# A transformer block with a gated state update: the gate products split into three rounded products, on one core

## The edit

The gate weights are split once, early in the run, into a rounded high part, which stays where the weights are, and a rounded low part, which goes to DRAM and is loaded again for each batch (three loads of 512 KB) into the buffer of the feed-forward's high features when these are done. ScalarE writes ps_n and in_n twice, rounded and plain, VectorE subtracts one from the other, and computes r * ps_n twice and its low part. Each float32 gate product becomes three rounded ones. In `rb` both blocks of r now end together. The feed-forward's unrounded features go through `x_ln`, the buffer of the first norm's rows, and no longer through `hT_a`; so the next batch's values (Pv) may come after the feed-forward, and stand beside the route step, while the load of the next rows (Nload_p) waits for the feed-forward. The list of steps is in another order.

```diff
-        w_u = sb("w_u", [P, 2 * NF, D])
-        w_r = sb("w_r", [P, 2 * NF, D])
-        w_n = sb("w_n", [P, 2 * NF, D])
...
+        w_u, w_u_hi = sb_over("w_u", [P, 2 * NF, D], f32, "w_u_hi", [P, 2 * NF, D], f32r)
+        w_r, w_r_hi = sb_over("w_r", [P, 2 * NF, D], f32, "w_r_hi", [P, 2 * NF, D], f32r)
+        w_n, w_n_hi = sb_over("w_n", [P, 2 * NF, D], f32, "w_n_hi", [P, 2 * NF, D], f32r)
+        GATES = ((w_r, w_r_hi), (w_u, w_u_hi), (w_n, w_n_hi))
...
-        hidden_sb = hT_a
...
+        hidden_sb = x_ln.rearrange("p (f u) d -> p f (u d)", f=NF)
         psnT = hT_a
-        hT = sb("hT", [P, NF, T])
+        hT, rp_lo = sb_over("hT", [P, NF, T], f32, "rp_lo", [P, NF, T], f32r)
...
+        w_lo = [gT_hi[:, 2 * k:2 * k + 2, :].rearrange("p a (c n) -> p (a c) n", n=D) for k in range(3)]
+        rp_hi = gT_hi[:, 6:8, :]
+        psn_hi, psn_lo, inn_hi, inn_lo = (gT_lo[:, 2 * k:2 * k + 2, :] for k in range(4))
...
+        first_hi = [gT_lo[:, 2 * k:2 * k + 2, :].rearrange("p a (c n) -> p (a c) n", n=D) for k in range(3)]
+        first_lo = [part.rearrange("p a (c n) -> p (a c) n", n=D)
+                    for part in (h3_parts[:, 0], h3_parts[:, 1], gT_lo[:, 6:8, :])]
...
+        d_w = nc.dram_tensor("d_w", [3, P, 2 * NF, D], f32, kind="Internal").ap()
...
-            "Ast.0 Ahide.0 Aload_ctx Bproj.0 Nload_p Ast.1 Ahide.1 Bln2_stat.0 Bproj.1 Fnew Bln2_stat.1 Apv.0 "
...
-            "Pmax.1 Apv.14 Ahide.15 Bbias_c Bln3_norm Apv.15 Anorm.3 Btable_gelu Pv.0 Bln3T Pmax.2 Pmax.3 Pv.1 "
-            "Bff1.0 Bff1.1 Pmax.4 Pstack1 Pmax.5 Bff1.2 Bff1.3 Bpsn_rstd Pmax.6 Pmax.7 Bff1.4 Bff1.5 Pmax.8 Pmax.9 "
-            "Bff1.6 Bff1.7 Pmax.10 Btable_exp Bff2.0 Pmax.11 Bpsn_stat.0 Pmax.12 Bff2.1 Pmax.13 Pmax.14 Bff2.2 "
-            "Pmax.15 Pmax.16 Bpsn_stat.1 Bpsn_stat.2 Bff2.3 Bpsn_stat.3 Bpsn_norm BxT Broute Btok Pmax.17 Pmax.18 "
-            "BrouteT Pmax.19 Binn_stat.0 Binn_norm BpsnT Brouted Bra.0 Pmax.20 Bra.1 Pmax.21 Binn_rstd BinnT Brb.0 "
-            "Brb.1 Psplit ActxT Nln1_stat.0 Bu.0 Nln1_stat.1 Bu.1 Aload_x Nln1_stat.2 Nln1_stat.3 Nln1_norm Pnegm "
-            "Bn.0 Bn.1 Ak2 Abias_a Nln1_rstd Aready ")
...
+            "Aprepare.1 Ast.15 Ahide.15 Apv.14 Bbias_c Bln3_norm Apv.15 Btable_gelu Anorm.3 Bln3T Pmax.2 Pmax.3 "
+            "Bff1.0 Bff1.1 Pmax.4 Pmax.5 Bff1.2 Bff1.3 Pmax.6 Pmax.7 Bff1.4 Bff1.5 Pmax.8 Bff1.6 Bff1.7 Pmax.9 "
+            "Pmax.10 Bff2.0 Pmax.11 Pmax.12 Bff2.1 Pmax.13 Pmax.14 Bpsn_rstd Bpsn_stat.0 Bff2.2 Pmax.15 Pmax.16 "
+            "Btable_exp Bff2.3 Bpsn_stat.1 Nload_p Bpsn_stat.2 Bpsn_stat.3 Bgates_lows BxT Pv.0 Bpsn_norm Broute "
+            "Pmax.17 Pv.1 Btok Pmax.18 Pmax.19 BrouteT BpsnT Bpsn_low Brouted Bra.0 Binn_stat.0 Binn_norm Pmax.20 "
+            "Bra.1 Binn_low Binn_rstd Pmax.21 BinnT Brb.0 Psplit Brb.1 Aload_x Abias_a Nln1_stat.0 ActxT "
+            "Nln1_stat.1 Bu.0 Pnegm Nln1_stat.2 Bu.1 Nln1_stat.3 Aready Nln1_norm Bn.0 Bn.1 Nln1_rstd Ak2 ")
...
-            + steps_of("Pstack0") + attend(8, 16) + maxes(0, 2) + attend(16, 18) + steps_of("Pstack1 Aprepare.1 Pv.0 Pv.1") + maxes(2, NMAX)
+            + steps_of("Pstack0") + attend(8, 16) + maxes(0, 2) + attend(16, 18) + steps_of("Pstack1 Aprepare.1 Pv.0 Pv.1") + steps_of("Asplit_gates") + maxes(2, NMAX)
...
                 sp.wait_ge(S["h1"], n("h1", b, 0))
+                if now.phase in ("fill2", "loop"):
+                    sp.wait_ge(S["gelu_lo"], n("gelu_lo", now.batch("B"), NFF))
                 sp.dma_start(x_ln[:, :, :], x_v[b[0] + b[1]]).then_inc(S["x_in"], 16)
...
+            def gates_lows_out(b, _):
+                for k in range(3):
+                    sp.wait_ge(gates_lo, k + 1)
+                    sp.dma_start(d_w[k], first_lo[k].bitcast(f32)).then_inc(gates_out, 16)
+            def gates_lows(b, _):
+                if now.phase == "fill2":
+                    sp.wait_ge(gates_out, 48)
+                sp.wait_ge(S["x3_done"], n("x3_done", b, NT))
+                for k in range(3):
+                    sp.dma_start(w_lo[k].bitcast(f32), d_w[k]).then_inc(S[f"w_lo_in{k}"], 16)
...
+            def gates_low(b, _):
+                for k, (w, _hi) in enumerate(GATES):
+                    pool.wait_ge(gates_hi, k + 1)
+                    pool.tensor_tensor(first_lo[k], w[:, :, :], first_hi[k].bitcast(f32), ALU.subtract)\
+                        .then_inc(gates_lo, 1)
...
+            def turned_parts(use, dst, dst_hi, name, gain, bias):
+                def step(b, _):
+                    for f in range(NF):
+                        ps = full(act, now, (use, f))
+                        for to, done in ((dst_hi, f"{name}_hi_done"), (dst, f"{name}_done")):
+                            act.activation(to[:, f, :], ps[:, :], ACT.Identity, scale=col(gain, f), bias=col(bias, f))\
+                               .then_inc(S[done], 1)
+                return step
+            def gates_high(b, _):
+                act.wait_ge(prepared, N_PREPARED)
+                for k, (w, _hi) in enumerate(GATES):
+                    act.activation(first_hi[k], w[:, :, :], ACT.Copy).then_inc(gates_hi, 1)
+                for k, (_w, hi) in enumerate(GATES):
+                    act.wait_ge(gates_lo, k + 1)
+                    act.activation(hi[:, :, :], first_hi[k].bitcast(f32), ACT.Copy).then_inc(gates_hi, 1)
...
+                dve.scalar_tensor_tensor(out=rp_hi[:, f, :], in0=t_r[:, f, :], scalar=1.0, in1=psnT[:, f, :],
+                                         op0=ALU.add, op1=ALU.mult).then_inc(S["rp_hi_done"], 1)
+                dve.wait_ge(S["rp_hi_done"], n("rp_hi_done", b, f + 1))
                 dve.scalar_tensor_tensor(out=t_r[:, f, :], in0=t_r[:, f, :], scalar=1.0, in1=psnT[:, f, :],
                                          op0=ALU.add, op1=ALU.mult).then_inc(S["rp_done"], 1)
+                dve.wait_ge(S["rp_done"], n("rp_done", b, f + 1))
+                dve.tensor_tensor(rp_lo[:, f, :], t_r[:, f, :], rp_hi[:, f, :].bitcast(f32), ALU.subtract)\
+                   .then_inc(S["rp_lo_done"], 1)
...
+            def low_of(name, src, hi, lo):
+                def step(b, _):
+                    for f in range(NF):
+                        dve.wait_ge(S[f"{name}_done"], n(f"{name}_done", b, f + 1))
+                        dve.tensor_tensor(lo[:, f, :], src[:, f, :], hi[:, f, :].bitcast(f32), ALU.subtract)\
+                           .then_inc(S[f"{name}_lo_done"], 1)
+                return step
...
-            def gate(use, w, first, first_ready, kts, starts=True, ends=True):
+            STATE, INPUT, RESET = ("psn", psn_hi, psn_lo, 0), ("inn", inn_hi, inn_lo, NF), ("rp", rp_hi, rp_lo, 0)
+            def by_high(b, ps, k, part, f, first, start):
+                name, hi, _, row = part
+                for kt in range(NF):
+                    if first:
+                        pe.wait_ge(S[f"{name}_hi_done"], n(f"{name}_hi_done", b, kt + 1))
+                    pe.matmul(ps[:, :], GATES[k][1][:, row + kt, f * P:f * P + P], hi[:, kt, :], start=start and kt == 0,
+                              stop=False)
+                    if first and kt == 0:
+                        pe.wait_ge(S[f"w_lo_in{k}"], n(f"w_lo_in{k}", b, 16))
+                    pe.matmul(ps[:, :], w_lo[k][:, row + kt, f * P:f * P + P], hi[:, kt, :], start=False, stop=False)
+            def by_low(b, ps, k, part, f, first, stop):
+                name, _, lo, row = part
+                for kt in range(NF):
+                    if first:
+                        pe.wait_ge(S[f"{name}_lo_done"], n(f"{name}_lo_done", b, kt + 1))
+                    last = pe.matmul(ps[:, :], GATES[k][1][:, row + kt, f * P:f * P + P], lo[:, kt, :], start=False,
+                                     stop=stop and kt == NF - 1)
+                return last
+            def reset_state(b, f):
+                ps = free(pe, now, b, ("r", f))
+                by_high(b, ps, 0, STATE, f, f == 0, True)
+                by_low(b, ps, 0, STATE, f, f == 0, False)
+            def reset_input(b, f):
+                tiles = [TILES[ring][k] for ring, k, _, _ in (PLACE[now.phase, ("r", g)] for g in range(2))]
+                by_high(b, tiles[f], 0, INPUT, f, f == 0, False)
+                for g in range(2 if f else 0):
+                    by_low(b, tiles[g], 0, INPUT, g, g == 0, True).then_inc(filled(now, ("r", g)), 1)
+            def gate(use, k, parts):
                 def step(b, f):
-                    ring, k, _, _ = PLACE[now.phase, (use, f)]
-                    ps = free(pe, now, b, (use, f)) if starts else TILES[ring][k]
-                    for kt in kts:
-                        rhs, ready, c = ((first, first_ready, kt + 1) if kt < NF else (hT, "inn_done", kt - NF + 1))
-                        if f == 0:
-                            pe.wait_ge(S[ready], n(ready, b, c))
-                        last = pe.matmul(ps[:, :], w[:, kt, f * P:f * P + P], rhs[:, kt % NF, :],
```

(31 more changed lines are left out.)

## What the kernel has to compute

```python
x = x + self_attention(ln(x), causal, 16 heads)            # -> ln1, q, k, v, proj
x = x + cross_attention(ln(x), ctx)                        # -> ln2, q2, k2, v2, proj2
x = x + gelu(ln(x) @ Wff1 + bff1) @ Wff2 + bff2            # -> ln3, ff1, ff2
tok    = ctx @ W_proj + b_proj
routed = softmax(x @ tok.T / 16) @ tok                     # -> route
ps_n, in_n = ln(x), ln(routed)                             # -> psn, inn
u = sigmoid([ps_n, in_n] @ W_u + b_u)                      # W_u, W_r, W_n: 512 x 256
r = sigmoid([ps_n, in_n] @ W_r + b_r)
c = tanh([r * ps_n, in_n] @ W_n + b_n)
out = ln((1 - u) * x + u * c)
```

## Where the time went without the edit

| | |
|---|---|
| time, median of 3 | 2273.91 us |
| profiled execution, time | 2272.39 us |
| profiled execution, span | 2270.6 us |
| TensorE matmul, busy | 2111.8 us (93%) |
| VectorE, busy | 1433.7 us (63%) |
| ScalarE, busy | 991.0 us (44%) |
| GpSimd, busy | 512.9 us (23%) |
| TensorE's share of the chain that ended last | 81% |
| mean granted TensorE clock | 0.972 |

### One profiled run, no edit

The page is one execution under the profiler, slowest core; times in us unless marked ns, Lnnn a source line. Parts: engine busy times, 40 slices in busy tenths (PEclk is TensorE's granted clock), DMA queues, the critical chain, the costliest instruction groups (busy, mean ns, idle before and its releaser), DMA issues.

```text
span 2270.6 us, 33143 instructions
## 1 busy us (share of the span) xinstructions
PE 2111.8 (93%) x12897; PEld 1276.3 (56%) x12897; DVE 1433.7 (63%) x2828; ACT 991.0 (44%) x1555; POOL 512.9 (23%) x719
## 2 busy tenths in 40 slices
PE   4789999999999999999999999999999999999996
PEld 2345647556565755646565564656556475656563
DVE  4375757666675767667576666757666675755443
ACT  1325354452535445254544525454453545445232
POOL 1112131321412132131212213121221412123111
PEclk8669999999999999999999999999999999999998
DMA  6413021030301103031120302112030210200000
GB/s 179 136 31 100 13 75 50 13 103 13 101 21 66 55 18 103 13 95 28 54 62 22 103 13 90 33 49 67 22 103 13 85 37 31 75 13 10 10 10 10
DMA packets 82459, 120.47 MB, mean 53 GB/s; under 512 B 15360, under 2 KB 38080, under 8 KB 82304
## 3 DMA queue, kind: packets, MB, share of 16 engines
q1 hardware_dynamic: 80000, 109.96, 16.1%
q0 software_dynamic: 2304, 8.39, 1.1%
HBM read 75.32 MB, written 41.94 MB: 52 GB/s over the span
## 4 chain that ended last, share of the span: by engine, by line
PE 81%; DVE 10%; ACT 4%; issue 2%; POOL 1%; SPq 1%; DMA 1%; DVEq 0%; ACTq 0%; POOLq 0%
PE bank L1324 11%; PE bank L1084 8%; PE acc L1205 6%; PE bank L1257 6%; PE bank L1244 5%; PE wide L1146 5%; PE wide L1193 5%; PE bank L1072 4%; PE bank L1272 3%; PE wide L1216 3%; PE bank L1167 3%; PE bank L1276 3%; PE bank L1262 3%; PE bank L1273 3%; PE bank L1093 2%
## 5 line engine op out<-in xcount | busy, mean ns | idle before, releaser
L742 ACT ACTIVATE probs<-wide 128x1024 f32<-128x1024 f32 (+2 forms) x384 | 321.3, 882 | 258.8 <-PE wide L1193 211.5
L907 DVE TENSOR_REDUCE negm<-wide 128x2 f32<-128x768 f32 (+3 forms) x352 | 381.6, 1119 | 45.8 <-PE wide L1154 43.7
L619 POOL TENSOR_TENSOR rstd<-ve,neg_half 128x4 f32<-128x4 f32 x96 | 97.5, 1016 | 1064.6 <-DVE ve L864 1064.6
L650 POOL TENSOR_SCALAR_AFFINE_SELECT probs<-probs 128x512 f32<-128x512 f32 x256 | 166.3, 652 | 627.9 <-ACT probs L742 627.3
L1146 PE MATMUL wide<-k_st,q_st 48*128 48x128 f32 (+3 forms) x1024 | 184.4, 406 | 25.4 <-DVE negm L907 12.5
L1205 PE MATMUL acc<-probs,v_sa 128*32 128x512 f32 (+3 forms) x2048 | 187.8, 449 | 2.9 <-POOL probs L650 2.8
L1193 PE MATMUL wide<-q_st,k_st 50*128 50x512 f32 (+3 forms) x1024 | 169.8, 378 | 19.9 <-ACT probs L742 11.4
L1193 PEld LDWEIGHTS wide<-q_st,k_st 50*128 50x128 f32 x1024 | 96.3, 189 | 121.1 <-ACT probs L742 50.7
L889 DVE TENSOR_TENSOR parts<-bank,parts 128x512 fp32r<-128x512 f32 x64 | 44.2, 692 | 173.5 <-ACT parts L693 171.3
L1272 PE MATMUL bank<-wff_hi,gT_hi 128*128 128x256 f32 x512 | 149.2, 291 | 0.0
L1146 PEld LDWEIGHTS wide<-k_st,q_st 48*128 48x128 f32 x1024 | 95.8, 198 | 93.7 <-issue 54.9
(11 more groups left out here) (166 smaller groups left out, 4225.1 us busy)
## 6 DMA issues: line engine op xcount, KB each, us to landing
q_st<-d_q SPq DMA_DIRECT2D x192, 128.0 KB, 3.1
k_st<-d_k SPq DMA_DIRECT2D x192, 128.0 KB, 3.4
d_q<-parts SPq DMA_DIRECT2D x64, 256.0 KB, 2.6
d_k<-parts SPq DMA_DIRECT2D x64, 256.0 KB, 2.0
x_ln<-in_x_dram SPq DMA_DIRECT2D x16, 512.0 KB, 3.9
xs<-in_x_dram SPq DMA_DIRECT2D x16, 512.0 KB, 3.9
out_dram<-gates POOLq DMA_DIRECT2D x16, 512.0 KB, 3.5
gates<-in_L_xattn_Wff_dram SPq DMA_DIRECT2D x2, 1024.0 KB, 6.7
```

The costliest lines, as they stand in the source:

```text
L650: pool.affine_select(out=block, in_=block, compare_op=ALU.is_ge, fill=0.0, base=0, pattern=[[0, HG], [1, P]], channel_multiplier=-1).then_ ...
L742: act.activation(heads.rearrange("p (r i) t -> p r i t", i=2), ps[:, :, 0:len(pairs) * w].rearrange("p i (r t) -> p r i t", t=w), ACT.Exp, ...
L907: dve.tensor_reduce(negm[:, qb, h:h + 2 * per].rearrange("p (m e) -> p e m", e=2), ps[:, :, 0:per * w].rearrange("p a (h w) -> p a h w", w ...
```

## Measured

Slower: a run takes 1.4% more time than it did.

The changed kernel takes 2304.88 us, the median of four runs (2301.38 to 2306.94), against 2273.61 us for the kernel before on the same chip. The ratio is 1.0137 with a 95% interval of 1.0119 to 1.0154: it is 31.3 us slower, where 46 us less was forecast.

A forecast was written before the change was run, and what follows sets the result against it. TensorE was taken to bound the kernel in the gates: 2274 - 61 (products) - 15 (values) + 20 (routed norm) + 5 (delay of u) + 5 (splitting weights) = 2228 us, 8 times in 10 between 2205 and 2250 us.

The forecast's parts named there:

- TensorE bounds the gates without a gap: In the gates, TensorE's products follow one another without a gap, so a cheaper product shortens the run directly if operands come in time.
- three rounded products cost 0.70 us where a float32 one costs 0.86: In the gates, three rounded products (0.235 us each) replace one float32 product, saving 0.16 us per product.
- The saving was booked for all 24 products, 61 us: In the gates, 0.16 us saved for each of 24 products: 3.8 us a batch, 61 us over 16 batches.
- ScalarE's four added blocks a batch: ScalarE writes four more blocks a batch, at about 0.7 us each.
- The second high block of the routed norm, 1 to 1.5 us a batch: At the routed norm, this block comes after three copies instead of two, holding TensorE further, about 20 us in all.
- Both blocks of r end together and delay u by 5 us in all: At gate r, both blocks now end together, which may delay u slightly, about 5 us in all.
- The next batch's attention values beside the route step gain 15 us: Values moved there can fill the 1.1 us a batch wait before the route step, up to 18 us; 15 us booked.
- The loads of the low parts cause no wait: Three loads start when the feed-forward ends and have some 9 us until first use, so no wait expected.
- splitting the weights costs 5 us: Splitting the gate weights once costs perhaps 5 us.
- The rival, delays of more than 4.9 us a batch and 2285 us: Longer ScalarE and VectorE chains, or loads, hold TensorE that long, cancelling product and route savings; chance of slower 0.05.

## Looking back

### Why the prediction was wrong

That the kernel became slower has one main cause: TensorE's granted clock. In the changed kernel TensorE pauses in every batch while it waits for the routed norm (the norm of the routed tokens), the clock falls to 1.2 GHz right behind, and the input half of gate r runs at 0.43 us a product instead of 0.24. With 17 dummy transposes a batch put into these pauses, and nothing else altered, the kernel took 2277.4 us instead of 2304.9, and against the kernel before in the same runs +4.9 us instead of +31.3. So 26 us hang on the fall of the clock. Without it the change would still not have gained the 46 us that were forecast: the saving in gate r did not reach the time of the kernel, and the new list of steps cost time where a gain was booked.

- **TensorE bounds the gates without a gap, and three rounded products cost 0.70 us where a float32 one costs 0.86.** Right as a price. Without a gap was wrong for r: the kernel before already waited 0.3 us for the routed norm, 0.76 us for its copy and 0.56 us in front of u in each batch. Where TensorE did set the time, at u and n, each stretch became 1.3 us shorter (7.41 to 6.11, 8.74 to 7.41), just 8 times 0.16 us, 42 us over 16 batches for the two.
- **The saving was booked for all 24 products, 61 us.** This step failed for the eight of gate r. The input half of r, its products with the routed norm, cannot start before the routed tokens are copied, normed and turned, and this chain, not TensorE, sets its start: with 1.7 us more TensorE work placed in front (half of the next batch's attention values), it still started 11.86 us after the first transpose of the state norm (the norm of the state, which is made first), against 11.82. Cheaper products ahead of a wait only lengthen the wait; the stretches from r's state half to its input half and from there to u got longer, by 0.8 and 2.0 us.
- **ScalarE's four added blocks a batch were priced only where the routed norm is copied.** The two blocks of the state norm were taken to be free. They stand on ScalarE's list in front of the copies of the routed tokens and push these from 2.36 to 3.63 us after the state norm's first transpose; the input half of r then starts at 11.82 instead of 10.43 us. With those two copies cut to 32 columns, the copies of the routed tokens and r's input half came 0.8 us earlier and the kernel took 2276.8 us. The delay of 1.4 us a batch, 22 us in all, was missing from the sum. The same copies also hold TensorE for 0.4 us a batch in the product that makes the routed tokens, a wait that the kernel before does not have and that is gone with the copies cut short.
- **The second high block of the routed norm, 1 to 1.5 us a batch.** Too high: 0.62 us, seen once the clock stayed up.
- **Both blocks of r end together and delay u by 5 us in all.** This delay did not come: TensorE waited 9.2 us for r's activations in front of u in the kernel before, and 5.4 us there in the changed one.
- **The clock was not in the sum at all.** The pauses together grew from 1.1 us a batch (0.32 and 0.76) to 2.3 us (1.54 and 0.76 in one batch), inside a stretch of 4.1 us with 1.8 us of work, and the clock, 1.00 from there to u in the kernel before, fell to a mean of 0.54 in the next stretch. The Trainium skill, "TensorE: Matmul & The Clock Gate", section "What's actually happening", states that the clock of the array has just these two levels, 1.2 and 2.4 GHz, and is chosen by how busy TensorE has lately been; the trace agrees, as the granted share is 1.0 or 0.5 at every moment of these traces, falls behind the pauses and is 1.00 again in u, behind r's dense products.
- **The next batch's attention values beside the route step gain 15 us.** Wrong: the gain was taken back elsewhere. The wait of 1.1 us there did go (17.8 us to 2.2 in all), but the values had covered ScalarE's rounding in front of the feed-forward, where 1.1 us a batch opened, and in the new list attention waits 0.8 us a batch for GpSimd's mask. The new list of steps, with the values there and float32 gates, took 2291.1 us, 18.6 us more than the kernel before, at the same mean clock. Its waits grew by 0.5 us a batch, half of the 0.9 us by which its batch is longer; the rest was not traced to an instruction.
- **The loads of the low parts cause no wait, and splitting the weights costs 5 us.** The first is right: no wait of TensorE names them, and they land in 4.2 us. The second is at most 1 us: the first feed-forward starts at 225.7 us instead of 224.6, and at 225.0 with the new list alone.
- **The rival, delays of more than 4.9 us a batch and 2285 us.** This was the side on which the time ended, given 5 in 100. Its mechanism was not what happened: TensorE's waits grew by 1.8 us a batch (from 4.73 to 6.57), not by more than 4.9. Beside the waits stands the clock, which it did not name: the stretch from r's input half to u took 6.4 us a batch, and 4.8 with the clock kept up.

Together: the cheaper gate products in the order of before took 2.7 us more than the kernel before, where the forecast had 31 us less; the order alone took 18.6 us more, where it had 15 us less; both together take 31.3 us more, 10 us above the sum of the two. The clock was low for 6.8 us a batch with both, 4.3 with the gates alone and 0.6 with the new order alone or in the kernel before. That may be where the 10 us come from; no run separates it.

### What to carry to other kernels

Before booking a gain for a cheaper product, ask for each one which wait stands behind it: ahead of a wait that another engine's chain sets, it only lengthens the pause. Then ask where the added copies stand in each engine's own list, for two copies of 0.67 us in front of the head of a chain cost as much as they are long, though their engine is 45% busy. And a pause on a TensorE that otherwise runs at 2.4 GHz has a second price: look at the granted clock in stretches of a few us behind every wait, and have independent work at hand, even useless work, for where it falls.

### What the runs showed of the hardware that was not expected

Adding work made the kernel faster: 17 transposes of the identity a batch, about 0.12 us each, took 26 us away. They kept the clock up. The Trainium skill, "TensorE: Matmul & The Clock Gate", section "Part 4: PE-mode transpose", says that a transpose does not count as busy for the clock in the same way; here the measurement decides, for with 17 added float32 transposes a batch the granted clock stayed at its upper level through r's input half in all of the twelve batches looked at, where without them it was low for 5.0 us of it in the mean. They did not keep it up everywhere: in three of these batches it fell in the feed-forward instead.

How long the clock is low goes with the idle time of TensorE in this place, but not strictly. Idle time a batch in front of the transposes of the routed norm and between them, then for its high blocks, and the time at the lower level in r's input half, as means of twelve batches in us:

| kernel | at the transposes | for the high blocks | clock low | in batches |
|---|---|---|---|---|
| changed | 1.5 | 0.9 | 5.0 | 12 |
| cheaper gates alone, order of before | 1.5 | 1.1 | 3.9 | 12 |
| changed, two plain copies cut short | 1.1 | 1.0 | 3.9 | 12 |
| changed, half of the values ahead of the wait | 0.3 | 1.4 | 1.4 | 5 |
| changed, pauses filled with transposes | 0.0 | 1.4 | 0.0 | 0 |
| new order alone, float32 gates | 0.4 | 0.8 | 0.6 | 2 |
| before | 0.3 | 0.8 | 0.0 | 0 |

The same kernel with about the same pauses kept its clock in one batch and lost it in another. What exactly decides was not tried.
